# A recurrent cross-attention kernel: the x part of the gates as one product of two steps, spread by DMA and put into PSUM by ScalarE

**Trace summary.** The page is one execution under the profiler, slowest core; times in us unless marked ns, Lnnn a source line. Parts: engine busy times, 40 slices in busy tenths (PEclk is TensorE's granted clock), DMA queues, the critical chain, the costliest instruction groups (busy, mean ns, idle before and its releaser), DMA issues.

```text
span 1193.3 us, 76186 instructions
## 1 busy us (share of the span) xinstructions
PE 1110.1 (93%) x34490; PEld 821.8 (69%) x34490; DVE 723.8 (61%) x3351; ACT 495.4 (42%) x1549; POOL 237.8 (20%) x584
## 2 busy tenths in 40 slices
PE   4999999999999989999999999989999999979998
PEld 2677777777777777777777777767777777744443
DVE  4456555555556556555556556555556656549998
ACT  1333333333333333333333333333333333339887
POOL 1011111111111111011111111111111111119997
PEclk9999999999999999999999999999999999989999
DMA  5000000000000000000000000000000000001222
GB/s 227 5 14 13 9 13 13 13 14 13 13 13 13 9 13 13 13 13 13 11 11 13 13 13 14 13 13 9 14 13 14 13 13 14 9 23 45 75 77 71
DMA packets 25459, 28.15 MB, mean 24 GB/s; under 512 B 3248, under 2 KB 20016, under 8 KB 24624
## 3 DMA queue, kind: packets, MB, share of 16 engines
q1 hardware_dynamic: 24416, 21.84, 5.7%
q10 hardware_dynamic: 720, 1.44, 0.3%
HBM read 19.08 MB, written 4.19 MB: 20 GB/s over the span
## 4 chain that ended last, share of the span: by engine, by line
PE 88%; DVE 4%; issue 4%; ACT 2%; DMA 1%; POOL 0%; SPq 0%; POOLq 0%
PE bank L774 25%; PE bank L799 17%; PE bank L906 9%; PE bank L755 7%; PE bank L792 7%; PE bank L764 5%; PE bank L747 5%; PE bank L807 3%; DVE aw L555 2%; PE bank L785 2%; PE bank L782 2%; PE bank L767 2%; ACT ctx_attn L431 1%; PE bank L823 1%; PE bank L744 1%
## 5 line engine op out<-in xcount | busy, mean ns | idle before, releaser
L774 PE MATMUL bank<-keys,hT 128*8 128x154 f32 (+3 forms) x8192 | 338.6, 295 | 5.0 <-issue 3.0
L799 PE MATMUL bank<-vals,aw 128*6 128x128 f32 (+3 forms) x8192 | 310.4, 273 | 7.9 <-issue 7.5
L774 PEld LDWEIGHTS bank<-keys,hT 128*8 128x8 f32 (+3 forms) x8192 | 190.5, 89 | 80.3 <-DVE hT L562 36.3
L799 PEld LDWEIGHTS bank<-vals,aw 128*8 128x8 f32 (+3 forms) x8192 | 208.3, 89 | 18.9 <-issue 16.5
L412 ACT ACTIVATE expo<-masked,neg_max 128x154 f32<-128x154 f32 x256 | 108.7, 424 | 232.5 <-DVE neg_max L542 232.5
L416 ACT ACTIVATE tg<-bank 128x128 f32<-128x128 f32 x256 | 71.0, 277 | 133.3 <-PE bank L755 132.4
L792 PE MATMUL bank<-tails,aw 128*8 128x128 f32 x2048 | 107.5, 274 | 16.1
L755 PE MATMUL bank<-wg,ctx_attn 128*32 128x128 f32 x2032 | 110.0, 279 | 13.2 <-ACT ctx_attn L431 1.6
L566 DVE TENSOR_REDUCE den<-expo 128x1 f32<-128x154 f32 x256 | 79.0, 309 | 63.1 <-ACT expo L412 63.1
L555 DVE TENSOR_TENSOR aw<-bank,cst 128x64 f32<-128x64 f32 x256 | 57.6, 225 | 97.0 <-PE bank L785 87.4
L906 PE MATMUL bank<-zT,ew 128*128 128x512 f32 x256 | 115.2, 604 | 0.0
(11 more groups left out here) (102 smaller groups left out, 1765.9 us busy)
## 6 DMA issues: line engine op xcount, KB each, us to landing
ctx_attn<-in_ctx_dup SPq DMA_DIRECT2D x4, 1024.0 KB, 12.7
xb<-in_x_tbd SPq DMA_DIRECT2D x64, 64.0 KB, 2.0
xo<-in_x_tbd SPq DMA_DIRECT2D x16, 256.0 KB, 2.6
out<-res SPq DMA_DIRECT2D x16, 256.0 KB, 2.0
xa<-in_x_tbd SPq DMA_DIRECT2D x63, 64.0 KB, 2.6
wf<-in_w_gates ACTq DMA_DIRECT2D x1, 832.0 KB, 12.3
ew<-in_expert_w SPq DMA_DIRECT2D x1, 512.0 KB, 15.4
bi<-in_b_ih ACTq DMA_DIRECT2D x1, 256.0 KB, 3.2
```

The source lines that it names most:

```text
L774: last = mm(ps_row[g][rows_of(j, width), :], pair_of(hT[g], j * NP + i, i), keys[:, g * J * NP + j * NP + i, :], start=(i == NP - 1), stop ...
L799: last = mm(ps_val[g][rows_of(j, width), :], pair_of(aw[g], j * NP + i, i), vals[:, g * J * NP + j * NP + i, :], start=False, stop=(i == 0 ...
```

**Starting point.**

| what | value |
|---|---|
| time, median of 2 runs | 1187.83 us (1187.38 to 1188.28) |
| the profiled execution: its own time, its span | 1195.12 us, 1193.3 us |
| granted TensorE clock, mean | 0.994 |
| busy: PE / DVE / ACT / POOL | 93% / 61% / 42% / 20% of the span |
| the chain that ended last: PE / DVE / issue / ACT | 88% / 4% / 4% / 2% |
| L755, products of the last attention | 110.0 us busy in 2032 matmuls |
| L764, products of h for the gates | 112.5 us busy in 2032 matmuls |
| ScalarE's copy of xT, 128 x 128 from PSUM (L389) | 0.25 us each |
| ScalarE's eviction of 128 x 512 of the keys (L408) | 0.60 us each |
| SyncE's loads of xb and xa, 64 KB: issue to landing, median | 2.0 and 2.6 us |

**Computes.**

```python
def attend(h):
    q = h @ Wq.T
    alpha = softmax(einsum('bc,bsc->bs', q, context))
    ctx = einsum('bs,bsc->bc', alpha, context)
    return tanh(concatenate([ctx, h], -1) @ Wout.T + b_out)

def step(carry, x_t):
    h, c, attn = carry
    gates = concatenate([x_t, attn], -1) @ W_ih.T + b_ih + h @ W_hh.T + b_hh
    i, f, g, o = split(gates, 4, axis=-1)
    c = sigmoid(f) * c + sigmoid(i) * tanh(g)
    h = sigmoid(o) * tanh(c)
    attn = attend(h)
    return (h, c, attn), attn

x = x + scan(step, layernorm(x))       # 128 steps
x = x + moe_ffn(layernorm(x))          # top 2 of 8 experts, gated by the mean over time
```

**Patch.** The x part of the gates is no longer added in place by eight products per step and group. For two steps at once the normalised x is the stationary side of one product with all four gates (in two halves of 256 columns, biases added first), giving rows (step, group, sequence) by 512 gate columns in bank 7. ScalarE copies these rows to SBUF; sixteen DMAs of 32 rows by 512 bytes, issued by SyncE, spread them into the gates' layout; ScalarE copies the right [128, 128] part into the gates' bank before the products of h are added. Layer norm 1 runs two steps sooner. `h_uses` is split into `h_gates` and `h_out`, the latter of the first group issued later; the attention's output moves to another bank, and so do the transposes of layer norm 2.

```diff
-        ps_atT = [bank[g][:, 128:128 + NB] for g in range(G)]
+        ps_atT = [bank[2 + g][:, 384:384 + NB] for g in range(G)]
...
+        ps_xg = bank[7][:, :]
...
+            def spread(n):
+                sp.wait_ge(s_xe, n + 1)
+                if n >= 2:
+                    for g in range(G):
+                        sp.wait_ge(s_in[g], 2 * n - 2)
+                for ug in range(U * G):
+                    for q in range(J):
+                        sp.dma_start(x_gates[n % 2][32 * q:32 * q + 32, ug, :],
+                                     x_rows[32 * ug:32 * ug + 32, 128 * q:128 * q + 128]).then_inc(s_xg[n % 2], 16)
...
             for n in range(STEPS2):
-                if n >= 1:
-                    sp.wait_ge(s_y, n)
-                    sp.dma_start(xb[:, :], x_tb[n * 128:(n + 1) * 128, :]).then_inc(s_xb, 16)
-                if n + 3 < STEPS2:
-                    load_xa(n + 3)
+                if n + 4 < STEPS2:
+                    load_xa(n + 4)
+                if n + 2 < STEPS2:
+                    spread(n + 2)
+                if n + 1 < STEPS2:
+                    sp.wait_ge(s_y, n + 1)
+                    sp.dma_start(xb[:, :], x_tb[(n + 1) * 128:(n + 2) * 128, :]).then_inc(s_xb, 16)
...
+            def copy_x_rows(n):
+                act.wait_ge(s_xp, n + 1)
+                if n >= 1:
+                    act.wait_ge(s_xg[(n - 1) % 2], SPREAD * ((n - 1) // 2 + 1))
+                act.copy(x_rows[:, :], ps_xg).then_inc(s_xe, 1)
...
+            def place_x_gates(t, g):
+                if t % U == 0:
+                    act.wait_ge(s_xg[t // U % 2], SPREAD * (t // U // 2 + 1))
+                if t >= 1:
+                    act.wait_ge(s_tg, 2 * t - 1 + g)
+                act.copy(ps_gates[g], x_gates[t // U % 2][:, t % U * G + g, :]).then_inc(s_in[g], 1)
...
             for t in range(T):
+                n = t // 2
                 gates_tanh(2 * t, 0)
                 if t >= 1:
                     attn(2 * t - 1, t - 1, 1)
                 c_tanh(2 * t, 0)
+                if t + 1 < T:
+                    place_x_gates(t + 1, 0)
                 gates_tanh(2 * t + 1, 1)
                 c_tanh(2 * t + 1, 1)
-                if t % 2 == 0 and t // 2 + 1 < STEPS2:
-                    copy_xT(t // 2 + 1)
-                if t % 2 == 1 and t >= 5:
-                    store_z(t // 2 - 2)
+                if t + 1 < T:
+                    place_x_gates(t + 1, 1)
+                if t % 2 == 0 and n >= 2:
+                    store_z(n - 2)
                 exps(2 * t, 0)
                 exps(2 * t + 1, 1)
+                if n + 2 < STEPS2:
+                    if t % 2 == 0:
+                        copy_xT(n + 2)
+                    else:
+                        copy_x_rows(n + 2)
                 scale_values(t)
...
+            def x_gate_rows(n, half):
+                if half == 0:
+                    pe.wait_ge(s_xc, n + 1)
+                    if n >= 1:
+                        pe.wait_ge(s_xe, n)
+                to, part = ps_xg[:, 256 * half:256 * half + 256], slice(2 * half, 2 * half + 2)
+                mm(to, ones[:, :], b3[:, part, :, :].rearrange("p q m h -> p (q m h)"), start=True, stop=False,
+                   skip_group_check=True)
+                last = mm(to, xT[n % 2][:, :], wg[:, 0, part, :, :].rearrange("p q m h -> p (q m h)"),
+                          start=False, stop=True, skip_group_check=True)
+                if half == 1:
+                    last.then_inc(s_xp, 1)
...
-            def h_uses(g, is_last):
+            def h_gates(t, g):
+                pe.wait_ge(s_in[g], t + 1)
                 for q in range(J):
+                    mm(ps_gates[g][quadrant(q), :], hT[g][:, PAD:], wg[:, 2, q, :, :], start=False, stop=False,
+                       skip_group_check=True)
+
+            def h_out(g):
+                for q in range(J):
+                    mm(ps_atT[g][quadrant(q), :], wh[:, quadrant(q)], hT[g][:, PAD:], start=True, stop=False,
                        skip_group_check=True)
...
             for t in range(T):
+                n = t // 2
                 ka, kb = 2 * t, 2 * t + 1
                 if t >= 1:
                     attn_gates(ka, t, 0)
-                    h_uses(1, False)
+                    h_gates(t, 1)
+                    h_out(1)
                     transpose_attn(kb - 2, 1)
-                if t % 2 == 0 and t // 2 + 1 < STEPS2:
-                    transpose_x(t // 2 + 1)
-                if t % 2 == 1 and t >= 3:
-                    transpose_y(t // 2 - 1)
-                if t % 2 == 1 and t >= 5:
-                    transpose_z(t // 2 - 2)
+                if t % 2 == 0 and n + 2 < STEPS2:
+                    transpose_x(n + 2)
+                if t % 2 == 0 and n >= 2:
+                    transpose_z(n - 2)
+                if t % 2 == 1 and n + 2 < STEPS2:
+                    x_gate_rows(n + 2, 0)
                 if t >= 1:
                     attn_gates(kb, t, 1)
-                if t + 1 < T:
-                    pe.wait_ge(s_tg, ka + 1)
-                    x_gates(t + 1, 0)
+                if t % 2 == 0 and n >= 1:
+                    transpose_y(n - 1)
+                if t % 2 == 1 and n + 2 < STEPS2:
+                    x_gate_rows(n + 2, 1)
                 pe.wait_ge(s_hT, ka + 1)
                 scores(0, (3, 2, 1, 0)).then_inc(s_sc, 1)
-                if t + 1 < T:
-                    pe.wait_ge(s_tg, kb + 1)
-                    x_gates(t + 1, 1)
                 pe.wait_ge(s_hT, kb + 1)
                 scores(1, (3, 2, 1))
                 transpose_exp(ka, 0)
                 scores(1, (0,)).then_inc(s_sc, 1)
-                h_uses(0, t == T - 1)
+                if t + 1 < T:
+                    h_gates(t + 1, 0)
                 tail_values(ka, 0)
                 values(0, (3, 2, 1))
                 transpose_exp(kb, 1)
+                h_out(0)
                 values(0, (0,)).then_inc(s_vl, 1)
```

More of the change, by code:

```diff
@@ L38 @@
 FV = FG - 1
+SPREAD = 16 * U * G * J
 C_ID = 0
@@ L48 @@
 C_ONE = C_BIG + PC
-C_ALL = C_ONE + NB
+C_ALL = C_ONE + 128
 SLOT = (1, 2, 3, 0)
@@ L77, in constants @@
             c[32 * j + 1 - half:32 * j + R:2, C_BIG + col] = BIG
-    c[[0, 32, 64], C_ONE:C_ONE + NB] = 1
+    c[[0, 32, 64], C_ONE:C_ONE + 128] = 1
     return c
@@ L122, in xattn_moe @@
         b3 = sb("b3", [128, J, 4, 32], BF16)
-        ones = sb("ones", [128, NB], BF16)
+        ones = sb("ones", [128, 128], BF16)
         onesf = sb("onesf", [B, 128], F32)
@@ L159, in xattn_moe @@
         xT = [sb(f"xT{n}", [128, U * B], F32) for n in range(2)]
+        x_rows = sb("x_rows", [128, J * 128], F32)
+        x_gates = [sb(f"x_gates{n}", [128, U * G, 128], F32) for n in range(2)]
         y = sb("y", [128, D], F32)
@@ L190, in xattn_moe @@
         ps_xT = bank[6][:, 0:128]
-        ps_zT = bank[6][:, 128:256]
-        ps_y = bank[7][:, 0:128]
+        ps_zT = bank[4][:, 128:256]
+        ps_y = bank[5][:, 128:256]
+        ps_xg = bank[7][:, :]
         s_kw = sem("kv_weights_loaded")
@@ L233, in xattn_moe @@
         s_xc = sem("ln1_copied")
+        s_xp = sem("x_gates_summed")
+        s_xe = sem("x_gates_copied")
+        s_xg = [sem(f"x_gates_spread{n}") for n in range(2)]
+        s_in = [sem(f"x_gates_placed{g}") for g in range(G)]
+        s_go = sem("gate_banks_opened")
         s_xb = sem("xb_loaded")
@@ L289, in load_xa @@
                 sp.dma_start(xa[:, :], x_tb[n * 128:(n + 1) * 128, :]).then_inc(s_xa, 16)
+            def spread(n):
[7 more added lines that the diff above has]
+                                     x_rows[32 * ug:32 * ug + 32, 128 * q:128 * q + 128]).then_inc(s_xg[n % 2], 16)
             load_xa(1)
             load_xa(2)
+            spread(0)
+            load_xa(3)
+            spread(1)
             for n in range(STEPS2):
-                if n >= 1:
-                    sp.wait_ge(s_y, n)
-                    sp.dma_start(xb[:, :], x_tb[n * 128:(n + 1) * 128, :]).then_inc(s_xb, 16)
-                if n + 3 < STEPS2:
-                    load_xa(n + 3)
+                if n + 4 < STEPS2:
[5 more added lines that the diff above has]
+                    sp.dma_start(xb[:, :], x_tb[(n + 1) * 128:(n + 2) * 128, :]).then_inc(s_xb, 16)
             def load_x(tile):
@@ L344, in _ @@
                 pack_tails(g)
-            rstd1(1)
+            for n in range(1, 4):
+                rstd1(n)
             for n in range(STEPS2):
[L347 to L350, removed]
                 if n >= 1:
                     rstd2(n - 1)
-            add_z(STEPS2 - 2)
+                if n + 4 < STEPS2:
+                    rstd1(n + 4)
+                if n >= 1:
+                    add_z(n - 1)
             rstd2(STEPS2 - 1)
@@ L408, in _ @@
                 act.activation(to, part, ACT.Copy, scale=-0.5).then_inc(s_kc, 1)
+                if n == 4:
+                    copy_x_rows(0)
+                    copy_xT(1)
+                if n == 8:
```

(89 more changed lines are left out.)

**Effect.** Slower: a run takes 14.2% more time than it did.

| | before | after |
|---|---|---|
| median | 1190.4 us (10 runs, 1187.4 to 1194.7) | 1360.9 us (11 runs, 1349.7 to 1370.2) |
| ratio to before | | 1.142, 95% interval 1.138 to 1.145 |
| the profiled execution: its own time, its span | 1195.1, 1193.3 us | 1360.7, 1358.9 us |
| granted TensorE clock, mean | 0.994 | 0.952 |
| PE busy | 93% | 86% |

The account below looks back on a forecast made before the run. TensorE was taken to bound the loop, with 88% of the chain of waits on it. A gain of 128 x 0.18 = 23 us, less about 6 us for ScalarE and the start, gave 1171 us, between 1148 and 1206 us.

Parts of the forecast that it names:

- sixteen issues at 0.33 to 0.45 us and 2.0 to 2.6 us of landing: SyncE's spread in each two steps: needs 7.3 to 9.8 us of about 10.6 us between row copy and placing copy.
- the strongest way to a slower kernel: SyncE's spread at 0.55 us an issue: 11.4 us needed, each pair stalled by 0.8 us, 1238 us in all.
- The chance of 0.18 for a slower kernel: Whole kernel: chance 0.18 slower, beside 0.33 faster by over 2% and 0.49 within 2%.
- TensorE's streaming is unchanged: Bias and x products on TensorE: 1.12 us for two steps before, and an estimated 1.12 us again for the new product.
- a better place of the work: Before the second group's scores about 0.12 us a step; second product of h in a wait, about 0.06 us more.
- fewer instructions on TensorE: Fewer instructions on TensorE were to gain a little; no size was given.
- ScalarE's two placing copies: Two copies a step on ScalarE, 0.25 us each, claimed to lie in its idle time.

**Why the prediction was wrong.**

The main cause is the time that SyncE takes to issue the spread. In each two steps ScalarE copies the x rows to SBUF, SyncE issues sixteen DMAs one after the other, and ScalarE's placing copy needs the last of them; that copy stands ahead of the next pair's row copy on ScalarE, so a late spread delays the next one. With four DMAs of the same total bytes, which leave the x gates in the wrong rows, the kernel took 1181.2 us in place of 1360.9; with sixteen of an eighth of the bytes it stayed at 1348.3; with half of the issues on GpSimd it took 1202.1; with only the row copy moved ahead of the exponentials 1203.9.

- *That sixteen issues at 0.33 to 0.45 us and 2.0 to 2.6 us of landing take 7.3 to 9.8 us, within the 10.6 us between the row copy and the placing copy.* This is the step that failed, by the price of an issue. The landing, 2.2 us in the median, and the time left, 10.4 us from the first issue to the placing copy with four DMAs, were about right. A DMA of the spread took 0.51 us even as the first of its burst, 0.59 us and 0.04 us until the next further on, and two or three in most sixteen took 0.7 to 1.8 us, 1.3 us in the mean. So a burst took 10.1 to 13.0 us, 12.0 us in the median or 0.75 us for each issue, and from the first issue to the placing copy it was 12.4 to 15.3 us, 13.7 us in the median. The mechanism had been named, as the strongest way to a slower kernel, with 0.55 us for an issue, 0.8 us more for a pair of steps, and 1238 us; a pair became 2.9 us longer than with four DMAs.

The chance of 0.18 for a slower kernel was too low for a margin of one microsecond. The prediction took single issues to last up to 0.64 us, but the trace of before had longer ones. Its loads of xa, nearly all issued right behind one of xb, took 0.44 us in the median and 0.61 us in the mean, because 13 of 63 took 0.8 to 2.0 us. One of the long ones, and then all 63 (ns: minimum/median/maximum):

```profile
613.30 1.15 SPq L289 DMA_DIRECT2D xa<-in_x_tbd  x1
```

```profile
L289 SPq DMA_DIRECT2D xa<-in_x_tbd x63: 327/436/1991, 7.6 to 1009.0; - x63
```

Priced by that mean and a gap of 0.04 us, sixteen issues take 10.4 us (an estimate) and fill the time left before any landing. The back-to-back issues at the very start of that trace, 0.39 to 0.65 us each, would have led only about to the limit: twelve of them took 6.1 us, so sixteen and a landing some 10.4 us, an estimate too.

- *That TensorE's streaming is unchanged, and that a better place of the work makes each step 0.18 us shorter, 23 us less 6 us in all.* This failed too, and the sign of what is left is luck. Without the wait for the spread, with four DMAs, the change measures 1181.2 us, 0.991 of before (0.988 to 0.995), about 9 us faster. But in the profiled executions the shortest pair of steps went from 15.09 us to 15.57 us: an undisturbed even step takes 7.54 us in both kernels, and an odd step, which has the new product, 8.03 us in place of 7.54 us. The new product with its biases was put at 1.12 us; in the chain with four DMAs it takes 1.28 us (biases, then x, for each half):

```profile
612.59 0.21 PE bank L778
612.80 0.43 PE bank L780 x2
...
613.60 0.21 PE bank L778
613.81 0.43 PE bank L780 x2
```

What became shorter are stops of TensorE for which the profile shows no wait ("issue"): 23.6 us in the loop of the kernel before, 1.2 us with four DMAs, and no more than 3.1 us in any kernel with the change. They made the mean pair of the loop 15.9 us before, against 15.7 us with four DMAs. The prediction had of this only that fewer instructions on TensorE give a little. Whether their number is the reason was not tried. The largest group of each kernel (us, times, longest), in the weighted values in both:

```profile
PE bank L799 <- issue: 7.5, 22, 0.6
```

```profile
PE bank L879 <- issue: 0.6, 2, 0.3
```

- *That ScalarE's two placing copies lie in its idle time.* The rows agree: with four DMAs these copies hold 0.5 us of the chain that ended last.
- *What the stall triggers was left out.* Where TensorE had idled for some 4 us, its granted clock fell to the lower of its two levels (1.2 and 2.4 GHz) for part of the next stretch, a mean of 0.64 over 3 us, and the second group's scores took 1.73 us instead of 0.98 us. About 20 us of the 171 us are put down to this, an estimate from the rows; in the kernels without the long wait the mean clock is 0.991 to 0.995.

**What to carry to other kernels.**

Count DMA issues, not only bytes: where many small DMAs must all land before an engine goes on, their time is the number of issues times the price of an issue in a row on that engine, plus one landing. Ask for each new transfer what releases it and what it releases; if the second stands ahead of the first on one engine, the transfer is in a loop, and its time is to be set against the loop's, not against the busy share of the engine that issues it. Moving one copy ahead of two others gave back 157 us, and handing half of the issues to GpSimd 159 us. Neither kernel, at 1203.9 and 1202.1 us, is faster than the one before, at 1190.4 us; the one with four DMAs, at 1181.2 us, shows what the wait costs but leaves the gates in the wrong rows. Price an operation by the mean of its rows, the long ones included, and by rows of the same kind of transfer where there are any. The Trainium skill (DMA: Bandwidth & Descriptors, Rules for kernel authors) advises to coalesce many small transfers. The runs here agree, 1181.2 us with four against 1360.9 us with sixteen, and show that the gain was not in the bytes.

**What the runs showed of the hardware.**

The price of an issue on SyncE hardly depended on the size: 591 ns in the median for 32 rows of 512 bytes and for 32 rows of 64 bytes, 602 ns for 128 rows of 512 bytes. It did depend on the transfer and on what went before. The first DMA of a spread, after a pause, took 0.51 us in the median. The same load of xb took 0.33 us alone, in the kernel before, and 0.58 us right behind a burst, as the timeline of SyncE in the kernel after shows:

```profile
635.17 11.93 SPq L310 DMA_DIRECT2D x_gates<-x_rows  x16
647.15 0.58 SPq L325 DMA_DIRECT2D xb<-in_x_tbd  x1
```

Why single issues take 0.7 us and more was not tried, but the trace has a trail. In the kernel after, between 60 and 1000 us, SyncE had 160 such issues, and in 140 of them a packet of an instruction queue (q8 or q14) began during the issue or at most 0.3 us ahead of it; of the 754 shorter ones this holds for 134. That the long ones wait for instructions is a guess from this.

In the kernel with half of the issues on GpSimd, GpSimd issued the same DMAs at 0.50 us each (4.01 us for eight). Between 100 and 1020 us, VectorE's operation that forms the terms of c was longer, up to 0.49 us in place of 0.23 us, in 47 of the 111 cases in which it ran beside these issues and in none of the 118 others. The one that forms h was longer, up to 0.36 us in place of 0.19 us, in 50 of the 53 cases in which it ran beside GpSimd's addition of 0.47 us, and in only one of the 175 others.
